# One decoder layer on eight cores: load order, the first rstd, the zero fills, a constant limit, the last item in halves and a new order

**Trace summary.** How to read it: one execution, slowest core, us unless ns; L and a number is a source line. 1 busy time by engine, 2 the same in 40 slices (tenths; PEclk the granted TensorE clock), 3 DMA queues, 4 the chain that set the end, 5 groups by cost and what they waited for, 6 DMA issues and landing times.

```text
span 68.5 us, 2594 instructions; the slowest of 8 cores (68.0 to 68.5 us)
## 1 busy us (share of the span) xinstructions
PE 55.3 (81%) x1052; PEld 34.3 (50%) x1052; DVE 46.2 (67%) x130; ACT 38.9 (57%) x76; POOL 35.9 (52%) x101
## 2 busy tenths in 40 slices
PE   0098998979899999979989988989977956837930
PEld 0024865837478866654754852754644332305720
DVE  5932849577890016164975979958989898999440
ACT  5222304982072985392259349278889796698610
POOL 5869898999889898004013028075054855411000
PEclk9999999999999999999999999999999999999655
DMA  0879950000000000000000000000000000000121
GB/s 0 187 115 284 295 174 26 0 0 10 0 0 14 0 0 10 0 0 10 0 5 0 10 0 0 10 0 5 0 10 0 0 0 0 0 0 0 38 77 38
DMA packets 2091, 2.25 MB, mean 33 GB/s; under 512 B 160, under 2 KB 1824, under 8 KB 2080
## 3 DMA queue, kind: packets, MB, share of 16 engines
q1 hardware_dynamic: 2080, 2.10, 11.4%
HBM read 1.84 MB, written 0.26 MB: 31 GB/s over the span
## 4 chain that ended last, share of the span: by engine, by line
PE 38%; DVE 23%; POOL 17%; ACT 10%; issue 8%; DVEq 0%; POOLq 0%
PE psum L671 8%; DVE c_neg L872 5%; PE psum L609 5%; PE psum L628 3%; PE psum L619 3%; POOL s_rstd L368 3%; POOL s_rstd L358 3%; ACT hidden L534 3%; ACT hidden L542 2%; PE psum L779 2%; PE psum L684 2%; PE psum L592 2%; DVE hidden L956 2%; PE psum L788 2%; DVE s_neg L872 2%
## 5 line engine op out<-in xcount | busy, mean ns | idle before, releaser
L872 DVE TENSOR_REDUCE c_neg<-psum 128x8 bf16<-128x1024 f32 x8 | 9.4, 1218 | 1.9 <-PE psum L619 1.9
L498 ACT ACTIVATE s_exp<-psum 128x1024 f32<-128x1024 f32 x8 | 8.1, 1034 | 1.9 <-PE psum L648 1.9
L498 ACT ACTIVATE c_exp<-psum 128x1024 f32<-128x1024 f32 x8 | 7.7, 1017 | 0.7 <-PE psum L648 0.7
L872 DVE TENSOR_REDUCE s_neg<-psum 128x8 bf16<-128x512 f32 x8 | 5.1, 685 | 1.9 <-PE psum L592 1.9
L671 PE MATMUL psum<-c_exp,c_v 128*32 128x128 f32 x128 | 5.2, 278 | 0.7 <-ACT c_exp L498 0.5
L671 PEld LDWEIGHTS psum<-c_exp,c_v 128*32 128x32 f32 x128 | 3.1, 109 | 4.3 <-ACT c_exp L498 3.4
L348 POOL TENSOR_SCALAR c_var<-c_mv 128x1 f32<-128x1 f32 x4 | 0.8, 191 | 8.0 <-DVE c_mv L844 7.9
L619 PE MATMUL psum<-c_k,c_q 32*128 32x512 f32 x32 | 4.6, 637 | 0.3 <-DVE c_o L885 0.2
L671 PE MATMUL psum<-s_exp,s_v 128*32 128x128 f32 x128 | 4.7, 277 | 0.1
L628 PE MATMUL psum<-c_q,c_k 32*128 32x128 f32 x128 | 4.7, 283 | 0.0
L609 PE MATMUL psum<-s_q,s_k 32*128 32x128 f32 x128 | 4.7, 283 | 0.0
(11 more groups left out here) (141 smaller groups left out, 141.7 us busy)
## 6 DMA issues: line engine op xcount, KB each, us to landing
w<-in_w_second SPq DMA_DIRECT2D x1, 832.0 KB, 7.5
c_kT<-in_ctx_t SPq DMA_DIRECT2D x1, 256.0 KB, 7.6
c_kn<-in_ctx_k SPq DMA_DIRECT2D x1, 256.0 KB, 7.9
out<-y_out SPq DMA_DIRECT2D x4, 64.0 KB, 1.6
w<-in_w_first SPq DMA_DIRECT2D x1, 193.0 KB, 3.8
x_in<-in_x SPq DMA_DIRECT2D x1, 192.0 KB, 4.1
x_in<-in_x SPq DMA_DIRECT2D x1, 64.0 KB, 1.8
```

What stands on the lines that cost most here:

```text
L498: nc.scalar.activation(exp[:, g % EXPS, 2 * half:2 * half + 2, :], two_banks(scores, g, half), ACT.Exp, scale=SCALE).then_inc(emptied[scor ...
L872: V.tensor_reduce(neg[:, g, 2 * half:2 * half + 2, 0:HPC], two_banks(name, g, half)[:, :, 0:HPC * width] .rearrange("p i (j k) -> p i j k" ...
```

**Starting point.**

| what | value |
| --- | --- |
| median time of 3 runs | 71.07 us (70.42 to 71.14) |
| the profiled execution: time, span of its slowest core | 70.36 us, 68.5 us |
| busy in that span: TensorE, VectorE, ScalarE, GpSimd | 55.3, 46.2, 38.9, 35.9 us |
| granted TensorE clock, eight cores | 0.964 to 1.000 of full speed |
| chain that ended last: TensorE, VectorE, GpSimd, ScalarE | 38, 23, 17, 10% |
| load of x of item 0: issue, then to landing | 0.73 us, 1.8 us |
| load of the later weights (832 KB): issue, then to landing | 2.10 us, 7.5 us |
| statistics of item 0 (L850): start, duration | 2.60 us, 0.77 us |
| variance of item 0 made ready for the power (L355) | 0.19 us |
| keys of item 0 over head slots on VectorE (L864) | 0.69 us |
| exponential of 1024 columns on ScalarE (L498) | 1.03 us |
| moments of the last item before the feed-forward layer (L842, L844) | 0.29 and 0.18 us |
| last down product (L788) | 0.59 us |

**Reference program.**

```python
# x, ctx: (32, 128, 128); every _layernorm is without parameters, eps 1e-5
def attn(x):                      # gets _layernorm(x)
    xn = _layernorm(x) * gamma + beta
    q, k, v = split(xn @ W_qkv.T)               # 16 heads
    scores = q @ k.T / sqrt(8); mask = (col <= row) & (col >= row - 32)
    return softmax(where(mask, scores, -inf)) @ v @ W_out.T + x
def xattn(q, ctx):                # no mask, no projections
    return softmax(q @ ctx.T / sqrt(8)) @ ctx
def act_quant(x):                 # per row
    scale = 127.0 / clip(max(abs(x)), 1e-5); return round(x * scale) / scale
def weight_quant(w):
    scale = 1.0 / clip(mean(abs(w)), 1e-5); return clip(round(w * scale), -1, 1) / scale
def bitlinear(x, w): return act_quant(x) @ weight_quant(w).T
def ffn(x):
    h = square(relu(bitlinear(x, w_gate))) * bitlinear(x, w_up)
    return bitlinear(h, w_down)
x = x + attn(_layernorm(x)); x = x + xattn(_layernorm(x), ctx); x = x + ffn(_layernorm(x))
```

**Change tried.**

- Loads: the affine parameters leave the first weight transfer and are loaded by ScalarE's queue; the value weights move from the first weight transfer to the second. All else stays on SyncE's queue in the old sequence.
- The rstd ahead of the first normalisation is made on ScalarE as exp(-0.5 ln(...)), for all three groups. A table set with both functions is loaded at the start.
- The zeros around the values (`s_v`, `c_v`) are written by ScalarE copies, and GpSimd keeps the ones.
- The mask of `s1` is put down with a product of 128 columns per row group, and one of 32 columns for the first block. The keys of item 1 are spread by VectorE straight from PSUM, as were those of item 0.
- The limit of the activation scale becomes a constant minimum on the factor, so the factor no longer reads the rstd; the values with the limit are made on GpSimd.
- The last item: its mean comes from the sum that the residual addition leaves. Its cross-attention maxima, its ReLU, square and gating, and its last shift, transposes, copies and down product go in halves.
- The order text is new; it has 16 `warm` steps where there were 13.

```diff
-const.0.0 negs.0.0 const.1.0 slots.0.0 slots.1.0 fill.0.0 sstats.0.0 seen.0.0@0 warm.0.0@7 fill.1.0 seentake.0.0
-spow.0.0 warm.1.0@7 warm.2.0@7 sbase.0.0 z.0.0 zT.0.0@0 fill.2.0 warm.3.0@7 xn.0.0 k0.0.0@0 sstats.0.1 sbase.1.0
-qp.0.0@1 sbase.2.0 sk1.0.0 v.0.0@2 qtake.0.0 spow.0.1 vtake.0.0 sstats.0.2 s1.0.0@6701 sbase.0.1 z.0.1 s2.0.0@4523
...
+const.0.0 warm.0.0@7 negs.0.0 fill.0.0 warm.1.0@7 slots.0.0 warm.2.0@7 const.1.0 cfill.0.0 warm.3.0@7 sstats.0.0
+warm.4.0@7 slots.1.0 sbase.0.0 spow.0.0 warm.5.0@7 sfill.0.0 z.0.0 sbase.1.0 seen.0.0@0 zT.0.0@1 sbase.2.0
+seentake.0.0 warm.6.0@7 xn.0.0 k0.0.0@1 sstats.0.1 qp.0.0@0 sk1.0.0 warm.7.0@7 sbase.0.1 qtake.0.0 spow.0.1 sstats.0.2
+s1.0.0@6701 sbase.1.1 z.0.1 spow.0.2 sbase.2.1 s2.0.0@2345 smax.0.0 sbase.0.2 z.0.2 smax.1.0 zT.0.1@6 sbase.1.2
+zT.0.2@7 xn.0.1 wsum.0.0 sbase.2.2 v.0.0@0 xn.0.2 snT.0.0@1 v.0.1@6 sntake.0.0 vtake.0.0 qp.0.1@7 ck1.0.0 sneg.0.0
+vtake.0.1 qtake.0.1 k0.0.1@0 sexp.0.0 kp.0.2@1 ck1.1.0 sk1.0.1 wcross.0.0@7 ck1.2.0 v.0.2@6 ktake.0.2 wmean.0.0
...
-                    eng.wait_ge(emptied["kp"], item)
+                    eng.wait_ge(emptied["kp"], item - EARLY + 1)
...
-        w1 = sb("w1", [128, 3 * D + 2])
-        w2 = sb("w2", [128, D + 3 * FF])
-        wqk, wv, gam, bet = w1[:, 0:2 * D], w1[:, 2 * D:3 * D], w1[:, 3 * D:3 * D + 1], w1[:, 3 * D + 1:3 * D + 2]
-        wo, wraw = w2[:, 0:D], w2[:, D:D + 3 * FF].rearrange("p (w n) -> p w n", w=3)
+        affine = sb("affine", [128, 2])
+        gam, bet = affine[:, 0:1], affine[:, 1:2]
+        wqk = sb("wqk", [128, 2 * D])
+        w2 = sb("w2", [128, 2 * D + 3 * FF])
+        wv, wo, wraw = w2[:, 0:D], w2[:, D:2 * D], w2[:, 2 * D:2 * D + 3 * FF].rearrange("p (w n) -> p w n", w=3)
...
             sp.dma_start(x_in[:, 0:GROUPS[0][1], :], x_v[:, 0:GROUPS[0][1], :]).then_inc(x_first, 16)
-            sp.dma_start(w1[:], w_first).then_inc(w1_in, 16)
+            sp.dma_start(wqk[:], w_first).then_inc(wqk_in, 16)
             sp.dma_start(x_in[:, GROUPS[0][1]:B, :], x_v[:, GROUPS[0][1]:B, :]).then_inc(x_others, 16)
             sp.dma_start(w2[:], w_second).then_inc(w2_in, 16)
             sp.dma_start(c_kT[:], ctx_t).then_inc(kT_in, 16)
...
-            def surround(v, signal):
-
-                G.memset(v[:].rearrange("p b h c -> p (b h) c")[:, :, VALUES:2 * VALUES], 0.0).then_inc(signal, 1)
-                G.memset(v[:, :, H, 0:VALUES], 0.0).then_inc(signal, 1)
-                G.memset(v[:, :, 0:H, HD:HD + 1], 1.0).then_inc(signal, 1)
-
...
 
...
-                    surround(c_v, c_set)
+                G.memset(s_v[:, :, 0:H, HD:HD + 1], 1.0).then_inc(v_set, 1)
+                G.memset(c_v[:, :, 0:H, HD:HD + 1], 1.0).then_inc(c_set, 1)
+                G.memset(minus_round[:], -ROUND).then_inc(rounds_set, 1)
+                G.memset(plus_round[:], ROUND).then_inc(rounds_set, 1)
...
-            def sstats(p, i):
-                items = items_of(p)
-                pool.wait_ge(s_stats, N_STATS * GROUPS[p][1])
-                G.tensor_scalar(s_var[:, 0, items], s_mv[:, items, 1], 1.0 + EPS, EPS * EPS, ALU.mult, ALU.add)\
-                    .then_inc(s_powed, 1)
-                pool.wait_ge(s_powed, 2 * p + 1)
-                G.tensor_tensor(s_rstd[:, 0, items], s_var[:, 0, items], minus_half[:, 0:len(each_of(p))], ALU.pow)\
-                    .then_inc(s_powed, 1)
...
                 sm, at = f_small[:, g], g * N_FSCALED
+                pool.wait_ge(f_maxed, g + 1)
+                pool.wait_ge(f_powed, g + 1)
+                G.tensor_scalar(sm[:, 0:1], sm[:, 8:9], f_rstd[:, g, 0:1], EPS, ALU.mult, ALU.max).then_inc(f_great, 1)
                 pool.wait_ge(f_great, g + 1)
...
-                G.tensor_scalar(sm[:, 7:8], sm[:, 6:7], 127.0, 0.0, ALU.mult, ALU.add).then_inc(f_scaled, 1)
+                G.tensor_scalar(sm[:, 7:8], sm[:, 6:7], 127.0, 1.0 / EPS, ALU.mult, ALU.mult).then_inc(f_scaled, 1)
...
-            act.wait_ge(half_set, 1)
-            nc.scalar.activation(table_scrap[:], minus_half[:, 0:1], ACT.Exp).then_inc(table_in, 1)
+            act.dma_start(affine[:], w_affine).then_inc(affine_in, 16)
+
+            nc.scalar.preload_act_table_set("natural_log_exp_and_others")
+
+            def surround(v, signal):
+                def step(g, i):
+
+                    if i == 0:
+                        act.wait_ge(zeros_set, 1)
+                        nc.scalar.copy(v[:].rearrange("p b h c -> p (b h) c")[:, :, VALUES:2 * VALUES],
+                                       zeros[:, 0:1].unsqueeze(2).to_broadcast([128, B * (H + 1), VALUES])).then_inc(signal, 1)
+                        nc.scalar.copy(v[:, :, H, 0:VALUES],
+                                       zeros[:, 0:1].unsqueeze(2).to_broadcast([128, B, VALUES])).then_inc(signal, 1)
+                return step
+
+            def spow(p, i):
+
+                items = items_of(p)
+                if p == 0:
+                    act.wait_ge(eps_set, 2)
+                act.wait_ge(s_stats, N_STATS * GROUPS[p][1])
+                nc.scalar.activation(s_var[:, 0, items], s_mv[:, items, 1], ACT.Ln, bias=eps_s[:, 0:1], scale=1.0 + EPS)\
+                    .then_inc(s_powed, 1)
+                act.wait_ge(s_powed, 2 * p + 1)
+                nc.scalar.activation(s_rstd[:, 0, items], s_var[:, 0, items], ACT.Exp, scale=-0.5).then_inc(s_powed, 1)
...
                 if p == 0:
-                    act.wait_ge(w1_in, 16)
+                    act.wait_ge(affine_in, 16)
...
-                    act.wait_ge(filled[scores], g + 1)
+
+                    act.wait_ge(filled[scores], g + 1 + (half if scores == "c2" and g == LAST else 0))
...
+            def last_relu(g, half):
+                act.wait_ge(filled["gate"], LAST + 1)
+                at = slice(half * FF // 2, (half + 1) * FF // 2)
+                nc.scalar.activation(hidden[:, LAST, at], bank("gate", LAST)[:, at], ACT.Relu)\
+                    .then_inc(emptied["gate"] if half else last_relued, 1)
+
+            def last_square(g, i):
+                act.wait_ge(emptied["gate"], LAST + 1)
+                nc.scalar.activation(hidden[:, LAST, FF // 2:FF], hidden[:, LAST, FF // 2:FF], ACT.Square)\
+                    .then_inc(last_squared, 1)
+
...
                 for i in range(CH):
                     rows = row_group(i)
-                    for c in range(BLOCKS):
-                        first = BAND if c else BAND + BLOCK
-                        mm(bank("s1", g, i)[by_head(c, BLOCK), 0:HPC * SEEN], ident_4[rows, :],
-                           seen[rows, first:first + SEEN].unsqueeze(1).to_broadcast([RG, HPC, SEEN]),
-                           start=True, stop=False, skip_group_check=True)
+                    mm(bank("s1", g, i)[:, 0:HPC * SEEN], unit[rows, :],
+                       seen[rows, BAND:BAND + SEEN].unsqueeze(1).to_broadcast([RG, HPC, SEEN]),
+                       start=True, stop=False, skip_group_check=True)
+
+                for i in range(CH):
+                    rows = row_group(i)
+                    mm(bank("s1", g, i)[0:BLOCK, 0:HPC * SEEN], ident_4[rows, :],
+                       seen[rows, BAND + BLOCK:BAND + BLOCK + SEEN].unsqueeze(1).to_broadcast([RG, HPC, SEEN]),
+                       start=True, stop=False, skip_group_check=True)
                 pe.wait_ge(emptied["qp"], GROUP_OF[g] + 1)
-                if g == 0:
-                    pe.wait_ge(emptied["k0"], 1)
+                if g < EARLY:
+                    pe.wait_ge(emptied["k0"], g + 1)
                 else:
-                    pe.wait_ge(s_k_alone, g)
+                    pe.wait_ge(s_k_alone, g - EARLY + 1)
...
+            def last_half_turned(half, i):
+                is_free(pe, "lnT", half)
+                pe.wait_ge(emptied["c1"], 2 * LAST + half + 1)
+                rows = slice(half * 2 * RG, (half + 1) * 2 * RG)
+                mm(bank("lnT", half)[rows, 0:S], c_neg[:, LAST, 2 * half:2 * half + 2].rearrange("p i r -> p (i r)"),
+                   ident_b[:], start=True, stop=True, skip_group_check=True).then_inc(filled["lnT"], 1)
+
...
                 is_free(pe, "v", p)
                 pe.wait_ge(emptied["zT"], p + 1)
+                if p == 0:
+                    pe.wait_ge(w2_in, 16)
...
+            def last_half_h_turn(half, i):
+                is_free(pe, "lhT", half)
+                pe.wait_ge(last_h_shifted, half + 1)
+                for c in range(FC // 2):
+                    at = slice(c * 128, (c + 1) * 128)
+                    last = tr(bank("lhT", half)[:, at], hidden[:, LAST, (half * FC // 2 + c) * 128:(half * FC // 2 + c + 1) * 128],
+                              ident[:])
+                last.then_inc(filled["lhT"], 1)
...
-            def down(g, i):
-                is_free(pe, "dn", g)
-                pe.wait_ge(emptied["hT"], g + 1)
+            def down(g, half):
+
+                if half == 0:
+                    is_free(pe, "dn", g)
+                if g == LAST:
```

(146 more changed lines are left out.)

70 lines of the change are left out of this document (26 added, 44 removed).

**Outcome.** Faster: a run takes 0.86% less time than it did.

The changed kernel takes 70.62 us (median of 20 runs, 69.78 to 71.34) against 71.08 us (median of 20 runs, 70.42 to 71.59). The ratio is 0.9914, 95% interval 0.9886 to 0.9942: faster by 0.9%, where 3.9% was forecast. The profiled execution took 70.51 us, its slowest core 68.7 us.

The account below looks back on a forecast made before the run. The start was taken to wait for item 0's normalised input, then item 1's keys, and TensorE to fill the middle; 1.3 us (start) plus 1.5 us (tail) made 2.8 us, 71.07 to 68.3 us, between 66.9 and 70.3.

Parts of the forecast that it names:

- The start: Until item 0's normalised input and item 1's keys are ready: 1.3 us counted as won in all.
- item 1's keys: Ended at 14.5 us on GpSimd after a ScalarE take; on VectorE they need 0.69 us straight from PSUM.
- item 0's statistics ahead of the 1.10 us cast: VectorE, start: statistics ended at 3.4 us behind the cast; ahead of it, GpSimd's fills gone, about 0.8 us won.
- the rstd on ScalarE: Start: 0.19 us multiply and 0.56 us power on GpSimd become two one-column ScalarE activations, perhaps 0.35 us less.
- the zero fill ahead of the normalised input: Start: the s_v fill, a ScalarE copy estimated at 0.7 us, stands ahead of the first xn; about 0.5 us lost.
- The middle: Long middle, TensorE working 26.06 of 27.30 us: new order, about the same work, passes on the start's gain with some loss.
- The end: Tail, last item: 1.0 us to the shifted activations and 0.9 us from halves, less 0.4 us, leaves 1.5 us saved.
- From the last item's sum to its shifted activations: Tail: VectorE limit gone, GpSimd rstd no longer ahead of the factor, 0.47 us of moments off the path; some 1.0 us.
- The halves of the last shift, transposes, copy and down product: Tail, last item: these steps (0.49, 0.98, 0.69, 0.59 us) overlap when done in halves; about 0.9 us saved.
- the limit off the last factor: Tail: per item the limit on VectorE goes, 0.21 us, twice.
- the 0.4 us that the sum took back: Tail: VectorE pays two more instructions and ScalarE stays nearly full, so 0.4 us is taken off the saving.
- The named way to slower: Item 0's value projection waits beyond 10 us for the largest load, TensorE stops behind it, middle bubble: 72.0 us; chance 0.08 slower.

**Why the prediction missed.**

The forecast was 68.3 us, between 66.9 and 70.3; the time is 70.62 us, a gain of 0.46 us where 2.8 were forecast. A change within 1% had been given a chance of 0.10.

**Main cause.** On six of the eight cores TensorE runs part or all of the stretch from about 6 to 14 us at half rate, and the change removed what had hidden that. On the slowest core the granted clock was 0.50 from 7.8 to 14.0 us, and item 0's second scores took 2.09 us there against 1.17 us on the fastest core. The row maxima of item 1's first scores started at 17.43 us on the one and at 14.17 us on the other, and both needed the same 51.3 us from there. Of the 3.3 us between them 2.2 are the rate: from the start of item 0's first scores to these maxima it took 9.22 us and 7.05. The other 1.1 us lay ahead of the scores, which began at 8.21 and 7.12 us. Four more products of zeros in the first 8 us, which nobody reads, brought the scores to the full rate and this stretch to 7.05 or 7.06 us on all eight cores, and the time to 0.967 of the kernel before, from 0.991. Without the eight products of zeros that stand ahead of the first scores the stretch took 8.5 to 9.0 us on all eight cores, and the ratio was 0.994.

**The start, forecast 1.3 us earlier.** This step failed. It took one core for eight and TensorE's rate for given. On the fastest core item 1's maxima did start 1.4 us earlier than the 15.55 us of before; on the slowest they started 1.9 us later. Before, item 1's keys ended at 14.4 to 14.5 us on GpSimd on all eight cores, and whatever rate TensorE had until then was free: two cores did item 0's first scores at the full rate and had their maxima at 8.93 us, another had them at 9.48, and item 1's maxima started at 15.53 to 15.57 us on all three. With five products of zeros added to the kernel before, item 0's maxima came up to 1.0 us earlier, item 1's stayed at 15.48 to 15.52 us on four cores with an early x, three at the full rate and one not, and the time did not move (ratio 1.004, 0.999 to 1.008). With the keys off GpSimd, TensorE is the bound there (busy 6.16 of 6.20 us), and its rate enters the time in full.

The sum of this step was also less than it seemed. The terms with a size come to 0.65 us: 0.8 for item 0's statistics ahead of the 1.10 us cast, 0.35 for the rstd on ScalarE, less 0.5 for the zero fill ahead of the normalised input. The other 0.65 us stood for item 1's keys and was not worked out. The copy of item 0's normalised input (L477) did start 0.2 to 0.8 us earlier on the eight cores, but in part by luck, as two errors cancelled. The statistics gained 0.4 us at most: they ended at 3.17 to 3.63 us where they had ended at 3.52 to 3.61, for on every core they now waited for item 0's x, which landed 1.9 to 2.4 us after its issue (1.8 to 2.2 before; why it came later on half of the cores was not tried). The rstd gave 0.3 us, as put in. The zero fill cost nothing that shows: from the start of the normalisation (L940) to that copy it is 0.89 to 1.04 us, where it was 1.04.

The Trainium skill (TensorE: Matmul & The Clock Gate, "What's actually happening") says that "the default state is throttled, and activity releases the throttle", and that the point of release varies from run to run. The traces agree with the first: without the eight early products of zeros the projections of item 0 took 1.19 us on all eight cores, and with them 0.68 us on four and 1.19 to 1.20 on the other four. These are cores of one launch, so here the point differs from core to core too.

**The later x.** The forecast overlooked that item 1's statistics stand ahead of item 0's keys on VectorE and wait for the later x, the load of items 1 to 3. They stood there before too, where it was hidden: they began at 5.7 to 6.6 us and the keys at 7.0 us on all eight cores. In the changed kernel they waited 2.08 us on the slowest core, TensorE idled 1.24 us for the keys, and after that its granted clock was down at 0.50. With the statistics moved behind the keys alone, the ratio was 0.982 (0.976 to 0.989) and one core in eight was still slow to the end of the second scores, so this is the smaller part: 0.9% from 0.991, beside 2.4% for the four products of zeros. With both edits the ratio was 0.961 (0.957 to 0.966).

**The middle, forecast to pass on the gain with some loss.** It lost 1.0 us: from item 1's maxima to the last item's first exponential 35.3 us before and 36.3 after. Nearly all of it, 0.9 us, lies between the exponentials of the third and of the last item (5.13 us before, 6.05 after), where the new order puts three feed-forward products of the first two items ahead of the last item's second scores (one before); the chain of waits goes through one of them, item 1's gate product (L824), and the copy that it waits for (L549), to those scores (L673; columns: start, us, what):

```profile
51.07 0.26 ACT c_negT L515
51.33 0.27 ACT xqT L549
51.60 0.14 issue
51.73 0.38 PE psum L824
52.11 1.10 PE psum L673 x32
```

That these products cause it is read from the chain and was not tried by itself.

**The end, forecast 1.5 us shorter.** The direction held and the size was too small: 2.7 us. From the last item's sum to its shifted activations 1.41 us went, where 1.0 was put in: 0.5 of it is the moments off the path, about as much the gating of another item, 0.67 us on VectorE, that no longer stands between and that the forecast did not have, and the rest mostly the limit. The halves of the last shift, transposes, copy and down product gave 0.82 us, where 0.9 was put in, the limit off the last factor gave 0.24 us, and the 0.4 us that the sum took back for a fuller VectorE and ScalarE were not paid.

**The named way to slower** did not happen. The value projection of item 0 started at 10.0 us on the fastest core and 12.8 us on the slowest, after the larger load had landed there (8.9 and 10.2 us), and on every core 0.6 to 2.6 us after.

With the four products of zeros that keep TensorE's rate, the ratio of 0.967 (0.960 to 0.974) is some 2.3 us of 71.1, still less than the 2.8 of the forecast, and made up otherwise: item 1's maxima start only 0.2 to 1.0 us earlier than the 15.55 us of before, the middle gives back 1.0, and the end gains more.

**What to carry to other kernels.**

When a change takes away a chain that several engines waited for, look at what that chain had hidden, first of all TensorE's rate in the first microseconds; compare the duration of the same product early and late in the trace, on every core. A time that is the slowest of eight cores needs a start that is steady on all eight: read the spread of one milestone over the cores, not the slowest core alone. A step that waits for a later transfer should not stand, on an engine that runs in order, ahead of a step that already has its data.

**What the runs showed of the hardware.**

- The granted clock can read 1.00 in stretches where TensorE works at half rate: without the eight early products of zeros the page's clock row is 9 in all forty slices, yet the first scores took 1.45 us and the second 2.09, as on the core whose granted clock was 0.50. The Trainium skill (TensorE: Matmul & The Clock Gate, "Seeing it yourself") warns that clock events in a trace can be unreliable; durations decide.
- On core 3 of the changed kernel TensorE fell back to the lower of its two levels (2.4 to 1.2 GHz, granted clock 1.00 to 0.50) at about 7.4 us, inside a gap of 1.24 us; of the 2.1 us from 5.7 to 7.8 it was busy for 0.90. It stayed there to about 14.2 us though it was then busy nearly all the time (6.16 of 6.20 us). On core 1 it fell between 7.5 and 8.0 us, with the scores already running; from 6 to 7 us it had been busy for 0.27 us.
- The same transfer of 192 KB lands 3.8 to 5.0 us after its issue from core to core of one launch of the changed kernel, and 3.9 to 6.4 us in the launch of the kernel before with five more products of zeros. In the first of these item 1's statistics, which wait for it, started between 5.45 and 6.68 us.
